# Expert 0's first three tiles gated from rows of batches 0 to 5, inside the end of the attention

## The edit

Ranks of expert 0 are cut at batch 6: `short`, what its count of batches 0 to 5 lacks of 384, is added to the later ranks, so that its first 384 places hold rows of batches 0 to 5 alone, and those of them that such rows don't fill stay empty. The first two tiles' rows are loaded behind phase 14. The first tile's gates stand in phase 15, where `busy(1)` was. Phases 16 and 17, which held the last batch's jobs, become straight code in which the second tile's gates and the first tile's result stand among those jobs; the third tile's gates follow. So the weights of expert 0 are loaded and split earlier (w1 in phases 14 and 15, half of it on VectorE alone, wo in 15 and behind), the last batch's root and the split of its rows move to GpSimd, and the expert buffers lie on the old `xs`, so that attention's and experts' buffers stand side by side. The plan is made behind the second tile's gates. All eight paddings now stand together before the fourth tile's rows.

```diff
-SLOT = (2, 1, 0)
+RING = (0, 2, 1)
 
 
 SWAPPED = (5, 3)
 
 
-OWN = {("k", 0): 6, ("o", NH - 1): 0, ("f", NH - 1): 2}
+OWN = {("k", 0): 6, ("o", NH - 1): 4, ("f", NH - 1): 5}
+
+
+CUT, AHEAD = 6, 3
...
+        stk = flat[:, 0:6144].bitcast(F16).rearrange("p (r w h n) -> p r w h n", r=3, w=2, h=4)
+        self.stk = [stk[:, RING[r]] for r in range(3)]
...
+        old = self.xs[:, :, :].rearrange("p t n -> p (t n)")
+        self.xT, self.xg = (old[:, 512 * i:512 * i + 512].bitcast(F16).rearrange("p (k n) -> p k n", k=8) for i in range(2))
+        self.sg, self.hh = (old[:, 1024 * i:1024 * i + 1024].rearrange("p (j n) -> p j n", j=2) for i in (1, 2))
+        self.hn = old[:, 3072:4096].bitcast(F16).rearrange("p (h n) -> p h n", h=2)
+        self.hT = old[:, 4096:5120].bitcast(F16).rearrange("p (h c n) -> p h c n", h=2, c=8)
+        self.yb = old[:, 5120:5632]
...
+        if b == CUT:
+            last = pe.matmul(m.psM[:, 16:24], m.ones[:, :], m.CS[:, :], start=True, stop=True)
+        if b == NB - 1:
+            pe.matmul(m.psM[:, 16:24], m.ones[:, :], m.CS[:, :], start=True, stop=False)
+            for i in range(2):
+                last = pe.matmul(m.psM[:, 16:24], m.ones[:, :], m.SEL[:, i, :], start=False, stop=(i == 1))
+        last.then_inc(S["ranked"], 1)
...
-    def busy(n):
-
-        pe.wait_ge(S["maxed"], 16 * NH)
-        pe.wait_ge(S["upper0"], 4)
-        for i in range(n):
-            pe.matmul(m.psum[:, 1, :], m.ones[:, :], m.wh[(0, 0)][:, 0, 512 * (i % 8):512 * (i % 8) + 512], start=True, stop=True)
-
     def early(n, bank=m.psT[0]):
 
         pe.wait_ge(S["dve_step"], 1)
@@ -383,10 +385,36 @@
 
     EARLY_IDLE = {("q", 0): 20, ("k", 1): 24}
 
-    IDLE = {("n", 2 * NH - 1): 3, ("b", NH - 1): 4, ("o", NH - 2): 3, ("f", NH - 2): 12, ("r", NB - 1): 7}
+    def first_gate(w, j, lo, hi):
+
+        pe.wait_ge(S["maxed"], 16 * NH)
+        pe.wait_ge(S["first_rows"], 16)
+        pe.wait_ge(S[f"lower{w}"], 4)
+        last = half_gate(pe, m, m.xT, w, j, lo, hi)
+        if w == 1 and hi == 12:
+            last.then_inc(S["gated"], 1)
+
+    def second_gate(j, w, lo, hi):
+
+        pe.wait_ge(S["hidden"], 1 + j)
+        pe.wait_ge(S["second_rows"], 16)
+        last = half_gate(pe, m, m.xg, w, j, lo, hi)
+        if w == 1 and hi == 12:
+            last.then_inc(S["gated"], 1)
+
+    def first_result():
+        pe.wait_ge(S["lower2"], 4)
+        pe.wait_ge(S["U"], 2 * NH)
+        for hp in range(2):
+            pe.wait_ge(S[("h_upper_flipped", "h_lower_flipped")[hp]], 16)
+            for c in range(8):
+                for wp in range(2 - hp):
+                    last = pe.matmul(m.psum[:, 6, :], m.hT[:, hp, c, :], m.wh[(0, 2)][:, wp, c * 512:c * 512 + 512],
+                                     start=(c == 0 and hp == 0 and wp == 0), stop=(c == 7 and hp == 1))
+        last.then_inc(S["result"], 1)
...
-                if ph == 15:
-                    busy(1)
+                if ph == NH - 1 and 1 <= s < 9:
+                    first_gate(0, (s - 1) // 4, 3 * ((s - 1) % 4), 3 * ((s - 1) % 4) + 3)
+                if ph == NH - 1 and s >= 10:
+                    first_gate(1, (s - 10) // 3, 4 * ((s - 10) % 3), 4 * ((s - 10) % 3) + 4)
...
+    weigh(*ready)
+    job("n", 2 * NH - 1)
+    job("b", NH - 1)
+    second_gate(0, 0, 0, 6)
+    job("o", NH - 2)
+    job("o", NH - 1)
+    second_gate(0, 0, 6, 12)
+    second_gate(0, 1, 0, 12)
+    job("f", NH - 2)
+    job("f", NH - 1)
+    second_gate(1, 0, 0, 6)
+    job("l", NB - 1)
+    second_gate(1, 0, 6, 12)
+    second_gate(1, 1, 0, 4)
+    job("r", NB - 1)
+    second_gate(1, 1, 4, 12)
+    first_result()
+
+
+def half_gate(pe, m, rows, w, j, lo, hi):
+
+    for i in range(lo, hi):
+        k, xp, wp = i // 3, (0, 0, 1)[i % 3], (0, 1, 0)[i % 3]
+        c = k * 1024 + j * 512
+        last = pe.matmul(m.psum[:, 2 * j + w, :], rows[:, 4 * xp + k, :], m.wh[(0, w)][:, wp, c:c + 512], start=(i == 0), stop=(i == 11))
+    return last
...
-                if ph == 16 and 8 <= s < 12:
-                    upper(act, m, S, 0, 1, s - 8)
-                if ph == 16 and s == 13:
-                    last_root()
-                if ph == LAST and s == 15:
-                    act.activation(m.warm[:, 0:1], m.epst[:, :], ACT.Silu)
+    act.activation(m.warm[:, 1:2], m.epst[:, :], ACT.Silu)
+    sums(2 * NH - 1)
+    silu(act, m, S, 0, 0, m.i0[:, 0:1])
+    silu(act, m, S, 0, 1, m.i0[:, 0:1])
+    act.wait_ge(S["weighed"], 8 * NH)
+    upper(act, m, S, 0, 2, 0)
+    job("b", NH - 1)
+    upper(act, m, S, 0, 2, 1)
+    upper(act, m, S, 0, 2, 2)
+    hidden_upper(act, m, S, 0)
+    upper(act, m, S, 0, 2, 3)
+    rows_upper(NB - 1)
+    silu(act, m, S, 1, 0, m.i0[:, 0:1])
+    job("f", NH - 2)
+    job("f", NH - 1)
+    act.wait_ge(S["top_gap"], NB)
+    act.activation(m.wt[:, :, 1], m.dd[:, :], ACT.Silu).then_inc(S["top_exp"], 1)
+    silu(act, m, S, 1, 1, m.i0[:, 0:1])
+    row_sums(act, m, S, 1, 0, m.wh[(1, 0)])
+    result_out(act, m, S, 0)
+    hidden_upper(act, m, S, 1)
+    for c in range(4):
+        upper(act, m, S, 1, 0, c)
+    row_sums(act, m, S, 1, 1, m.wh[(1, 1)])
+
+
+def silu(act, m, S, T, j, undo):
+
+    passed(act, S, "gated", T * 2 + (j + 1))
+    passed(act, S, "hidden", T * 2)
+    act.activation(m.sg[:, j, :], m.psum[:, 2 * j, :], ACT.Silu, scale=undo).then_inc(S["silu"], 1)
+
+
+def hidden_upper(act, m, S, T):
+
+    passed(act, S, "h_scale", T + 1)
+    passed(act, S, "h_upper_flipped", T * 16)
+    act.activation(m.hn[:, 0, :], m.hh[:, :, :].rearrange("p j n -> p (j n)"), ACT.Copy, scale=m.hm[:, 2:3]).then_inc(S["h_upper"], 1)
+
+
+def result_out(act, m, S, P, done="result_out"):
+
+    passed(act, S, "result", P + 1)
+    passed(act, S, "h_undone", P + 1)
+    passed(act, S, "result_kept", P * 16)
+    act.activation(m.yb[:, :], m.psum[:, 6, :], ACT.Copy, scale=m.iv[:, 0:1]).then_inc(S[done], 1)
+
+
+def place(m, e, w):
+
+    return m.stg[:, (2, 1, 2)[w] if e == 0 else w, :]
...
+def vector_upper(dve, m, S, e, w, c):
+
+    cols = slice(1024 * c, 1024 * c + 1024)
+    dve.wait_ge(S[f"scales{w}"], e + 1)
+    dve.tensor_scalar(m.wh[(e % 2, w)][:, 0, cols], place(m, e, w)[:, cols], m.scw[:, w:w + 1], None, ALU.mult).then_inc(S[f"upper{w}"], 1)
...
+        rk = m.RK[:, 2 * b:2 * b + 2, :]
+        if b == CUT:
+            step.more(dve.tensor_copy(m.before[:, :], m.psM[:, 16:17]))
+            step(dve.tensor_copy(rk, m.psM[:, 0:16].rearrange("p (i e) -> p i e", i=2)))
+            step(dve.scalar_tensor_tensor(out=m.short[:, :], in0=m.before[:, :], scalar=128.0 * AHEAD, in1=m.before[:, :], op0=ALU.max, op1=ALU.subtract))
+            empties(dve.tensor_scalar(rk[:, :, 0], rk[:, :, 0], m.short[:, 0:1], None, ALU.add), S, ("r", b))
+            return
+        if b == NB - 1:
+            dve.tensor_copy(m.total[:, :], m.psM[:, 16:24]).then_inc(S["totals"], 1)
+        empties(dve.tensor_copy(rk, m.psM[:, 0:16].rearrange("p (i e) -> p i e", i=2)), S, ("r", b))
...
+        if ph == 14 and s in (10, 13):
+            peaks(dve, step, m, S, 0, 1, s // 13)
+        if ph == 15 and s in (0, 1):
+            peaks(dve, step, m, S, 0, 1, 2 + s)
+        if ph == 15 and s == 3:
+            scales(dve, step, m, S, 0, 1)
+        if ph == 15 and s == 4:
+            for c in range(2):
+                vector_upper(dve, m, S, 0, 1, c)
+        if ph == 15 and s == 5:
+            for c in range(2, 4):
+                vector_upper(dve, m, S, 0, 1, c)
         if ph == 15 and 5 <= s < 9:
-            peaks(dve, step, m, S, 0, 1, s - 5)
+            lower(dve, m, S, 0, 1, s - 5)
+        if ph == 15 and 9 <= s < 13:
+            peaks(dve, step, m, S, 0, 2, s - 9)
+        if ph == 15 and s == 14:
+            scales(dve, step, m, S, 0, 2)
         if ph == 15 and s == 15:
-            scales(dve, step, m, S, 0, 1)
-        if ph == 16 and s == 6:
-            lower(dve, m, S, 0, 1, 0)
-        if ph == 17 and s == 3:
-            lower(dve, m, S, 0, 1, 1)
-        if ph == 17 and s == 7:
-            dve.wait_ge(S["rows_lower"], NB - 1)
-            rows_lower(dve, m, S, NB - 1)
+            dve.wait_ge(S["first_notes"], 16)
+            note(dve, m, S, 0, 0)
+            take_share(dve, m, S, 0)
...
+    b = NB - 1
+    job("n", 2 * NH - 1)
+    hidden(dve, m, S, 0, 0)
+    hidden(dve, m, S, 0, 1)
+    hidden_scale(dve, m, S, 0)
+    job("o", NH - 2)
+    x1_stats(b, 0)
+    job("o", NH - 1)
+    x1_stats(b, 1)
+    x1_guess(b)
+    hold(dve, m, S, 0)
+    dve.wait_ge(S["second_notes"], 16)
+    note(dve, m, S, 1, 0)
+    lower(dve, m, S, 0, 2, 0)
+    hidden_lower(dve, m, S, 0)
+    result_scale(dve, m, S, 0, m.c2[:, 0:1])
+    take_share(dve, m, S, 1)
+    undo_result(dve, m, S, 0)
+    lower(dve, m, S, 0, 2, 1)
+    x1_apply(b, 0)
+    x1_apply(b, 1)
+    lower(dve, m, S, 0, 2, 2)
+    lower(dve, m, S, 0, 2, 3)
+    hidden(dve, m, S, 1, 0)
+    job("l", b)
+    choose(b)
+    gap(b)
+    shares(b)
+    job("r", b)
+    places(b)
...
```

(138 more changed lines are left out.)

371 lines of the change are left out of this document (144 added, 227 removed).

## What the kernel has to compute

```python
x = x + jnp.tanh(g_xattn[0]) * _L0_xattn_ref(_layernorm(x), ctx_2048, ctx_2048, encoding, Wq, bq, Wk, bk, Wv, bv, Wm, bm)
x = x + jnp.tanh(g_ffn[0]) * _L0_ffn_ref(_layernorm(x), gate_w, w0, w1, wo, ...)
# in _L0_xattn_ref, for each batch:
scores = jnp.einsum('bdhn,bdhm->bhnm', q, k) / np.float32(np.sqrt(HD))
prob = jax.nn.softmax(scores, axis=-1)
x = jnp.einsum('bhnm,bdhm->bdhn', prob, v)
out = jnp.einsum('oi,bin->bon', Wm, x.reshape(b, d_model, n)) + bm[None, :, None]
# in _L0_ffn_ref:
logits = jnp.einsum('td,de->te', x, gate_w)
top_logits, top_idx = jax.lax.top_k(logits, K)            # K = 2, E = 8
top_w = jax.nn.softmax(top_logits, axis=-1)
cw = jnp.zeros((T, E)).at[jnp.arange(T)[:, None], top_idx].add(top_w)
for e in range(E):
    h = jax.nn.silu(x @ w0[e]) * (x @ w1[e])              # w0, w1: 512 x 1024
    out = out + cw[:, e:e + 1] * (h @ wo[e])              # wo: 1024 x 512
```

## Baseline

| | before |
|---|---|
| median of the runs | 1132.97 us |
| the profiled execution's span | 1132.9 us |
| TensorE matmul busy | 1079.9 us (95%) |
| VectorE busy | 798.0 us (70%) |
| ScalarE busy | 685.0 us (60%) |
| GpSimd busy | 378.8 us (33%) |
| VectorE, product of a half tile (L1500) / split of a quarter weight (L620) / split of a hidden tile (L1519) | 0.685 / 1.279 / 1.284 us each |
| ScalarE, one exp (L545) | 0.688 us |
| last phase's end, first gates of a tile | 562 us, 591 us |
| chain that ended last | PE 76%, DVE 10%, ACT 7%, issue 4%, DMA 2% |
| tiles (indirect DMAs that add a result) | 34 |

### One profiled run, no edit

How to read it: one execution, slowest core, us unless ns; L and a number is a source line. 1 busy time by engine, 2 the same in 40 slices (tenths; PEclk the granted TensorE clock), 3 DMA queues, 4 the chain that set the end, 5 groups by cost and what they waited for, 6 DMA issues and landing times.

```text
span 1132.9 us, 19006 instructions
## 1 busy us (share of the span) xinstructions
PE 1079.9 (95%) x5972; PEld 442.7 (39%) x5972; DVE 798.0 (70%) x1595; ACT 685.0 (60%) x934; POOL 378.8 (33%) x489
## 2 busy tenths in 40 slices
PE   8998999999999999988989999999999999999997
PEld 3322333333333333332334444444444444444443
DVE  6877898898988897888377575756547565655632
ACT  2176777777777777788765474646446464653421
POOL 3672745858484864522220011110111101111101
PEclk9898999999999999999999999999999999999999
DMA  6335634423234323202268585758658586873443
GB/s 200 115 71 185 210 108 172 117 100 110 74 113 137 110 79 104 80 36 88 81 218 266 137 218 95 210 124 218 146 91 213 121 219 141 205 169 57 71 62 47
DMA packets 182671, 150.60 MB, mean 133 GB/s; under 512 B 122672, under 2 KB 144176, under 8 KB 182576
## 3 DMA queue, kind: packets, MB, share of 16 engines
q1 hardware_dynamic: 171920, 129.10, 40.1%
q0 software_dynamic: 7456, 17.57, 8.3%
q10 hardware_dynamic: 3200, 2.74, 0.9%
HBM read 73.80 MB, written 41.23 MB: 102 GB/s over the span
## 4 chain that ended last, share of the span: by engine, by line
PE 76%; DVE 10%; ACT 7%; issue 4%; DMA 2%; SPq 1%; POOL 0%; POOLq 0%; DVEq 0%; ACTq 0%
PE psum L1295 36%; PE psum L1296 10%; PE psum L364 6%; PE psum L351 6%; PE psum L240 6%; ACT W L545 5%; DVE MX L737 5%; PE psum L339 3%; PE psum L289 3%; PE psum L256 2%; PE psum L381 1%; PE psum L271 1%; ACT W L495 1%; PE psum L308 1%; PE psum L277 1%
## 5 line engine op out<-in xcount | busy, mean ns | idle before, releaser
L545 ACT ACTIVATE W<-psum,es 128x512 f32<-128x512 f32 x512 | 321.5, 688 | 73.4 <-PE psum L351 71.8
L737 DVE TENSOR_REDUCE MX<-psum 128x2 f32<-128x1024 f32 x256 | 310.3, 1219 | 54.5 <-PE psum L339 52.2
L1295 PE MATMUL psum<-W,xT 128*128 128x512 f16 x1248 | 273.7, 379 | 0.3 <-DMA xT<-Xs 0.3
L1295 PEld LDWEIGHTS psum<-W,xT 128*128 128x128 f16 x1248 | 121.5, 98 | 148.9 <-issue 3.6
L351 PE MATMUL psum<-stg 50*128 50x512 f16 x512 | 144.0, 389 | 21.0 <-ACT W L545 16.2
L1568 POOL DMA_INDIRECT out<-yb,target x34 | 53.1, 1562 | 291.7 <-ACT yb L1397 289.2
L1500 DVE TENSOR_TENSOR hh<-sg,psum 128x512 f32<-128x512 f32 x68 | 46.2, 685 | 142.8 <-ACT sg L1384 142.7
L1295 PE MATMUL psum<-W,hT 128*128 128x512 f16 x648 | 144.3, 379 | 0.0
L364 PE MATMUL psum<-W 128*32 128x512 f32 x1024 | 137.3, 608 | 0.0
L1384 ACT ACTIVATE sg<-psum,i 128x512 f32<-128x512 f32 x68 | 46.3, 680 | 142.4 <-PE psum L1295 119.8
L620 DVE SCALAR_TENSOR_TENSOR W<-stg,scw,W 128x1024 f16<-128x1024 f32 x96 | 117.2, 1279 | 11.4 <-ACT W L613 11.4
(11 more groups left out here) (241 smaller groups left out, 1354.2 us busy)
## 6 DMA issues: line engine op xcount, KB each, us to landing
stg<-in_w SPq DMA_DIRECT2D x16, 2048.0 KB, 9.6
stg<-in_wo SPq DMA_DIRECT2D x8, 2048.0 KB, 10.1
stg<-scr SPq DMA_DIRECT2D x186, 64.0 KB, 2.3
Xs<-zero SPq DMA_DIRECT2D x40, 264.0 KB, 3.1
scr<-W SPq DMA_DIRECT2D x32, 256.0 KB, 3.4
W<-W SPq DMA_DIRECT2D x60, 128.0 KB, 2.1
xs<-in_x SPq DMA_DIRECT2D x8, 512.0 KB, 4.2
out<-xs SPq DMA_DIRECT2D x8, 512.0 KB, 3.1
```

Of the source, the lines that this page charges most:

```text
L545: act.activation(m.Pb[:, c % 2, hh, :], m.psT[tile % 2], ACT.Exp, scale=m.es[:, hb // 2:hb // 2 + 1]).then_inc(S["exped"], 1)
L737: dve.tensor_reduce(m.MX[:, hb % 2, c0:c0 + 9:8], m.psS[tile % 2], AX_X, ALU.max, negate=True).then_inc(S["maxed"], 1)
L1295: return pe.matmul(out, rows, m.wh[(e % 2, w)][:, wp, cols], start=start, stop=stop)
```

## A guess before measuring

TensorE, hardly ever idle from the third tile's gates on, was taken to set the end: 18 to 19 us won there, 2 to 3 given back, so 1133 - 16 = 1117 us, range 1107 to 1128.

## Timing with the edit

Change in run time: -1.2%.

| | before | after |
|---|---|---|
| median of the runs | 1131.95 us (4 runs, 1127.16 to 1133.18) | 1118.72 us (4 runs, 1116.11 to 1121.46) |
| ratio | | 0.9882, 95% interval 0.9861 to 0.9903 |
| span of the profiled execution | 1132.9 us | 1119.6 us |
| adding DMAs (tiles) | 34 | 34 |

The kernel is 13.2 us faster (11 to 16 by the interval). The page of the kernel after: busy times by engine, and the granted clock of each fortieth of the span in tenths.

A forecast was written before the change was run, and what follows sets the result against it.

The forecast's parts named there:

- The last phase stretches by 4 us: Last attention phase and the one before: first tile's gates and more VectorE weight scaling, estimated 4 us for both.
- The ranks come near 593 us: Last batch's chain: TensorE's in-order work, VectorE's some 10 us of hidden products and splits, GpSimd's little; ranks near 593 us.
- 10.7 us of real tail work: TensorE behind 562 us: about 10.7 us of tail work, plus second tile's gates and first result, 10.5 + 5.3.
- The third tile's gates start at 600 to 602 us, 18 to 19 us earlier: TensorE behind the ranks: 7 us of gates and result, then the third tile's gates; 18 to 19 us won.
- Gates amid the last phase pay: Last attention phase: the first tile's gates (10.5 us) replace 16 dummy matmuls (some 3.5 us).
- Padding and transposes on SyncE give 2 to 3 us back: Ahead of the second tile's result: padding now stands with the hidden transposes, giving perhaps 2 to 3 us back.
- The cause of that wait: Ahead of the second tile's result: padding, formerly ahead of the second tile, now stands with the hidden transposes; 2 to 3 us.
- The other side: Expert 0 far below 384 rows in batches 0 to 5: one more 15.6 us tile, plus stretch, 1136 us; slower 0.06.

The follow-up runs named there:

- 14 dummies: The kernel after with counts asserted, plus 14 dummy matmuls between the third tile's gates and the second tile's result: 1119.61 us, ratio 0.9886.
- 20 dummies: 20 dummy matmuls before the flips of x: with 14 in the later wait, on the base, 1119.52 us; on the exchanged-weights kernel, 1117.42 us.

## Afterwards

### Why the prediction was right, point by point

It forecast 1117 us (1107 to 1128); the median is 1118.72. The main cause of the gain is that expert 0's first two tiles no longer wait for the last batch's chain (layernorm, logits, ranks, scatter): the third tile's gates start at 599.19 us instead of 619.71, and the count of tiles is 34 in both kernels. What was right is the path and the sum; two of its terms came out for other reasons or in another size, and one of them by luck.

- *The last phase stretches by 4 us.* It stretched by 5.1 (31.1 to 36.3 us), while the phase before it, which was expected to share in it, didn't (33 us in both). Of the cause, the forecast named both halves. The same load in dummy matmuls, put into the kernel before, made the phase 4.1 us longer, and the weight scaling on VectorE without the gates made it 2.9 longer. Together they cost 5.1, less than their sum.
- *The ranks come near 593 us, because VectorE gets some 10 us of hidden products and splits in the chain ahead of them; GpSimd's root adds a little.* They came at 592.09, and the chain from the phase's end to the ranks grew by 9.8 us. The number is right, but the reason isn't, so this is luck. 6.5 of the 9.8 lie between the output projection and the flips of the normalized x (6.9 us before, 13.4 after). There VectorE's added splits were done at 580.77 us, and it then sat idle for 2.12 us until GpSimd's root, 576.79 to 582.75 us, was done; on ScalarE that root had taken 0.21 us. 2.9 more lie between flips and logits, where TensorE has six gates in its order, with the clock at half. From the logits to the ranks, where VectorE picks the experts, it is 4.1 us before and 4.2 after, and VectorE was idle for 3.25 us ahead of that. With root and normalizing put on VectorE ahead of its splits, the flips came 4.3 us earlier, but the kernel took 1123.7 us against 1121.35 of its base (the kernel after with its counts asserted at run time). The forecast's "10.7 us of real tail work" on TensorE are some 8.4 us of matmuls; most of the rest is idle time between them.
- *The third tile's gates start at 600 to 602 us, 18 to 19 us earlier.* They start at 599.19, 20.5 us earlier. 1.4 us of that is no work of the change: the profiled execution of before had a lower clock, 0.83, between 40 and 60 us. 19.1 are left.
- *Gates amid the last phase pay.* With the first tile's gates put behind the phase and one dummy matmul left in each place, the kernel took 1126.36 us against 1121.35 of its base. By medians, ratios and traces that is 4 to 7 us of the gain.
- *Padding and transposes on SyncE give 2 to 3 us back.* This is the term that was mis-sized: they gave back 6.8. The wait before the second result was 4.21 us, and the clock behind it, which the forecast had no term for, cost another 2.6: 72 matmuls took 18.33 us instead of 15.7. 20.5 - 4.2 - 2.6 = 13.7 us, against 13.3 of the spans. Without the 1.4 us of the other clock that is 12.3 us, where the forecast had 16. The Trainium skill, "TensorE: Matmul & The Clock Gate", Part 1, gives the start-to-start time of a 512-column matmul as 426.7 ns cold and 215.7 ns warm; by that rule, 2.6 us are an estimated 12 matmuls at half clock. The trace agrees: 5 matmuls in the 2.07 us up to 616 us, at 0.41 us each, and 12 in the next 4 us, of which, by the same two figures, some 7 were at half clock.
- *The cause of that wait.* SyncE's order was named rightly, but it isn't the last obstacle. The second tile's transposes put ahead of SyncE's waits removed the 4.21 us and left the kernel at 1121.8 us, the base's time, since 5.11 us of idle came up before the fourth tile's gates. Those waited for a silu behind ScalarE's weight halves, which waited for a maximum that GpSimd started 6 us late. Only with SyncE's order mended and expert 1's two weights exchanged too, so that the row sum fell into ScalarE's idle time and the maximum was asked for earlier, did it fall to 1116.02 us, 5 to 6 us below its base.
- *The other side.* An extra tile would have cost 15.6 us. Counting the reference's choices, expert 0 has 382 rows in batches 0 to 5, two places stay empty, and the count of tiles is the same 34.

### What to carry to other kernels

Real work put in the place of dummy matmuls is paid for twice where the engine had little slack: once as its own load and once as the other engines' work that it needs earlier; try each alone in the old kernel to see which of them costs. Behind every wait of some microseconds on TensorE, look at the length of the next matmuls too: here the clock's fall cost more than half as much as the wait. When a step moves to an idle engine, ask whether it lies in the chain: a root of 0.2 us on ScalarE became 6 us on GpSimd, and TensorE's longest idle stretch here ended only with it. And where several queues are late together, mending the one named by the wait only brings up the next; follow the chain back to the queue that all of them wait for before sizing the gain.

### What was not expected of the hardware

**GpSimd's maximum over partitions starts 6 us late.** In the kernel after it starts 5.98 us behind the last scatter, though its inputs were there 1.4 us before that scatter ended; before the change the same gap was 5.92 us. With the maximum of expert 1's w1 asked for ahead of the scatters, the delay moved to it and the next one had none, though four scatters stood between. GpSimd's timeline of that run:

```profile
594.41 0.38 POOL L725 PARTITION_ALL_REDUCE mxa<-mxr  x1 [7.41 <-issue]
...
599.13 0.96 POOL L1215 DMA_INDIRECT Xs<-W,POS  x1 [0.30 <-issue]
600.14 0.31 POOL L725 PARTITION_ALL_REDUCE mxa<-mxr  x1
```

So it isn't the switch from a scatter to a maximum. The list of that line's instructions in the kernel after has a configuration instruction, for the last time just ahead of the late start, at 600.2 us:

```profile
L725 POOLq MODIFY_POOL_CONFIG  x8: 11/14/43, 475.4 to 600.2; - x8
```

The eight stand in pairs, at 475.4, 533.2, 550.7 and 600.2 us, each time behind ordinary GpSimd operations. The maximum starts 5.6 to 5.7 us behind three of the pairs, and 8.3 us behind the one at 550.7, where it waited for VectorE; in the run with the exchanged weights it is 7.2 us, behind a pair at 587.2. The 20 maxima from 615 us on, with only adding DMAs between them, have neither the instruction nor the delay.

The Trainium skill, "GPSIMD Engine Reference", section 2.1 on instruction dispatch, says that the first call to a freshly loaded kernel pays about 6 us "with no visible profile instruction". In size this case's traces agree (5.7 us from the instruction to the maximum), but here it is paid again each time ordinary operations come between two maxima. No run here took the configuration away, so that it is the cause is not shown.

**A short wait can be enough for the clock, but its length alone doesn't tell.** With 2.91 us of idle left behind 14 dummies the granted clock over the next 6 us was 0.72. Behind 20 dummies a wait of 1.60 us left it at 1.00 in one run, and one of 1.91 us in another was followed by 0.50 two microseconds later. Yet in the kernel before, a wait of 2.24 us ahead of the second tile's gates left it at 1.00, and the 48 matmuls took the full-clock 10.52 us.
